# Two selective scans in a twelve-block decoder: other memories for decays and drives in the first, no drives by GpSimd in the second

## What was changed

In the first scan the decays move from three SBUF tiles to a ring of two pairs of PSUM banks (ScalarE writes them there), and the drives, of VectorE and GpSimd alike, go to one ring of three SBUF tiles instead of one pair of PSUM banks and one SBUF tile. The spread row of B moves to bank 6, and the side products have bank 7 alone instead of banks 5 to 7. In the second scan the decays (three SBUF tiles), the drives (one pair of PSUM banks) and the three side banks stay, but VectorE makes all 64 drives: GpSimd's share, its DMA loads and its tile go. The due tables of both stages are replaced.

```diff
-    SHARE = 4
-    def __init__(self, c, s, w, name, blocks, per_group, banks, ybanks, drive):
+    def __init__(self, c, s, w, name, blocks, per_group, share, banks, ybanks, decays, drives):
-        self.decay, self.drive = [s.sb(f"decay{n}", [P, 2, GT]) for n in range(3)], drive
+        self.decay, self.drive = decays, drives
-        self.bcol, self.offer, self.skip = [s.sb(f"bcol{n}", [P, GT]) for n in range(2)], s.sb("offer", [P, 2, GT]), ...
+        self.bcol, self.skip = [s.sb(f"bcol{n}", [P, GT]) for n in range(2 if share else 0)], ...
     def shared(self, N):
-        return N % self.SHARE == self.SHARE - 1
+        return self.share and N % self.share == self.share - 1
...
         # scalar, "decay"
-            if N >= 3:
-                act.wait_ge(*self.scanned.at(N - 3))
+            if N >= len(self.decay):
+                act.wait_ge(*self.scanned.at(N - len(self.decay)))
...
         # vector, "drive"
-            if N:
-                dve.wait_ge(*self.scanned.at(N - 2 if self.shared(N - 1) else N - 1))
+            if N >= len(self.drive):
+                dve.wait_ge(*self.scanned.at(N - len(self.drive)))
...
         # vector, "scan"
-            dve.tensor_tensor_scan(flat(self.state[N % 4]), flat(self.decay[N % 3]), flat(drive), 0.0, ...)
+            dve.tensor_tensor_scan(flat(self.state[N % 4]), flat(self.decay[N % len(self.decay)]), flat(self.drive[N % len(self.drive)]), 0.0, ...)
...
         # gpsimd, "offer"
-            if N >= self.SHARE:
-                pool.wait_ge(*self.scanned.at(N - self.SHARE))
+            if N >= len(self.drive):
+                pool.wait_ge(*self.scanned.at(N - len(self.drive)))
-            pool.tensor_tensor(self.offer[:, :, :], dtx[:, :, :], ...)
+            pool.tensor_tensor(self.drive[N % len(self.drive)][:, :, :], dtx[:, :, :], ...)
...
-MAMBA_BY_STEP = {"crow": -4.23, "brow": -2.01, "decay": -1.33, "drive": -0.7, "scan": -0.3, "sum": 0.94, "weigh": 5.35}
-MAMBA_BY_SHARE = {"bload": -5.49, "offer": 4.93}
-MAMBA_BY_UNIT = {"finish": 16.41}
-MAMBA_BY_GROUP = {... "inner": (-25.96, -24.39, -24.01, -21.78), ... "conv": (-23.78, -23.18, -22.88, -19.72), "gate": (-22.47, -21.63, -21.3, -19.14), ...}
+MAMBA_BY_STEP = {"brow": -1.86, "drive": -1.31, "decay": -0.65, "scan": -0.62, "crow": -0.01, "sum": 1.17, "weigh": 4.88}
+MAMBA_BY_SHARE = {"bload": -1.33, "offer": 5.36}
+MAMBA_BY_UNIT = {"finish": 16.63}
+MAMBA_BY_GROUP = {... "inner": (-24.99, -24.69, -21.85, -19.86), "gate": (-24.73, -22.65, -20.25, -18.87), "conv": (-24.63, -22.78, -20.89, -18.75), ...}
 def mamba(c, s, w, name, taps=4):
-    scan = Scan(c, s, w, name, NB, 32, c.banks[4:5], c.banks[0:2], c.twins[1])
+    scan = Scan(c, s, w, name, NB, 32, 4, c.banks[6:7], c.banks[0:2], c.twins[1:3], [s.sb(f"drive{n}", [P, 2, GT]) for n in range(3)])
-    side = Planned(s, "side", c.banks[5:8], ...)
+    side = Planned(s, "side", c.banks[7:8], ...)
...
-SSM_BY_STEP = {"brow": -1.7, "weigh": -1.61, "drive": -1.01, "crow": -0.46, "decay": -0.43, "scan": -0.41, "sum": 2.11}
-SSM_BY_SHARE = {"bload": -2.46, "offer": -1.97}
+SSM_BY_STEP = {"crow": -3.6, "decay": -1.9, "drive": -1.26, "scan": -0.84, "brow": -0.3, "weigh": -0.22, "sum": 1.97}
 def sequence_ssm(c, s, w, name, taps=3, rank=16):
-    scan = Scan(c, s, w, name, KC, 16, c.banks[4:5], c.banks[0:2], c.twins[1])
+    scan = Scan(c, s, w, name, KC, 16, 0, c.banks[4:5], c.banks[0:2], [s.sb(f"decay{n}", [P, 2, GT]) for n in range(3)], c.twins[1:2])
```

More of the change, by code:

```diff
@@ L1120 @@
 class Scan:
-    SHARE = 4
-    def __init__(self, c, s, w, name, blocks, per_group, banks, ybanks, drive):
-        self.c, self.blocks, self.per_group = c, blocks, per_group
+    def __init__(self, c, s, w, name, blocks, per_group, share, banks, ybanks, decays, drives):
+        self.c, self.blocks, self.per_group, self.share = c, blocks, per_group, share
         self.kept_rows = c.nc.dram_tensor(name + "_bc", (2, 2 * NSTATE, GT), F32, kind="Internal").ap()
         self.raw, self.select = w["select"], s.sb("select3", [6 * NSTATE, NSTATE, P], BF16)
-        self.decay, self.drive = [s.sb(f"decay{n}", [P, 2, GT]) for n in range(3)], drive
+        self.decay, self.drive = decays, drives
         self.state, self.ccol = [s.sb(f"state{n}", [P, 2, GT]) for n in range(4)], [s.sb(f"ccol{n}", [P, GT]) for n in range(4)]
-        self.bcol, self.offer, self.skip = [s.sb(f"bcol{n}", [P, GT]) for n in range(2)], s.sb("offer", [P, 2, GT]), s.sb("skip", [P, blocks, P])
+        self.bcol, self.skip = [s.sb(f"bcol{n}", [P, GT]) for n in range(2 if share else 0)], s.sb("skip", [P, blocks, P])
         self.mid, self.rest = s.sb("mid", [2 * NSTATE, GT], BF16), s.sb("rest", [2 * NSTATE, GT])
@@ L1144, in shared @@
     def shared(self, N):
-        return N % self.SHARE == self.SHARE - 1
+        return self.share and N % self.share == self.share - 1
     def fill(self, N):
-        return (self.SHARE - 1) * (N // self.SHARE) + N % self.SHARE
+        return (self.share - 1) * (N // self.share) + N % self.share if self.share else N
     def sync(self, what, N, bc, ready):
@@ L1158, in sync @@
                     sp.wait_ge(*self.cgot[last % 4].at(last // 4))
-                for last in range(end // self.SHARE - 2, end // self.SHARE):
-                    sp.wait_ge(*self.bgot[last % 2].at(last // 2))
+                if self.share:
+                    for last in range(end // self.share - 2, end // self.share):
+                        sp.wait_ge(*self.bgot[last % 2].at(last // 2))
             sp.dma_start(self.kept_rows[N % 2], bc[:, :]).then_inc(*self.kept.up(16))
@@ L1170, in sync @@
         elif what == "bload":
-            n, row = N // self.SHARE, N % 16
+            n, row = N // self.share, N % 16
             if n >= 2:
@@ L1221, in scalar @@
                 act.wait_ge(*ready)
-            if N >= 3:
-                act.wait_ge(*self.scanned.at(N - 3))
+            if N >= len(self.decay):
+                act.wait_ge(*self.scanned.at(N - len(self.decay)))
             for m in range(2):
-                t = act.activation(self.decay[N % 3][:, m, :], dt[:, m, :], ACT.Exp, scale=A[:, m, n:n + 1])
+                t = act.activation(self.decay[N % len(self.decay)][:, m, :], dt[:, m, :], ACT.Exp, scale=A[:, m, n:n + 1])
             t.then_inc(*self.decayed.up())
@@ L1232, in vector @@
                 dve.wait_ge(*ready)
-            if N:
-                dve.wait_ge(*self.scanned.at(N - 2 if self.shared(N - 1) else N - 1))
+            if N >= len(self.drive):
+                dve.wait_ge(*self.scanned.at(N - len(self.drive)))
             at = self.fill(N)
             dve.wait_ge(*self.brow.filled(at))
-            dve.tensor_tensor(self.drive[:, :, :], dtx[:, :, :], self.brow.bank(at)[:, :].unsqueeze(1).broadcast_to([P, 2, GT]),
+            dve.tensor_tensor(self.drive[N % len(self.drive)][:, :, :], dtx[:, :, :], self.brow.bank(at)[:, :].unsqueeze(1).broadcast_to([P, 2, GT]),
                               ALU.mult).then_inc(*self.brow.done(at))
@@ L1244, in vector @@
             if self.shared(N):
-                dve.wait_ge(*self.offered.at(N // self.SHARE))
-                drive = self.offer
+                dve.wait_ge(*self.offered.at(N // self.share))
             else:
                 dve.wait_ge(*self.brow.emptied(self.fill(N)))
-                drive = self.drive
-            dve.tensor_tensor_scan(flat(self.state[N % 4]), flat(self.decay[N % 3]), flat(drive), 0.0, ALU.mult, ALU.add).then_inc(*self.scanned.up())
+            dve.tensor_tensor_scan(flat(self.state[N % 4]), flat(self.decay[N % len(self.decay)]), flat(self.drive[N % len(self.drive)]), 0.0, ALU.mult, ALU.add).then_inc(*self.scanned.up())
     def gpsimd(self, what, N, dtx, ready):
@@ L1254, in gpsimd @@
         if what == "offer":
-            if N % 16 == self.SHARE - 1:
+            if N % 16 == self.share - 1:
                 pool.wait_ge(*ready)
-            if N >= self.SHARE:
-                pool.wait_ge(*self.scanned.at(N - self.SHARE))
-            n = N // self.SHARE
+            if N >= len(self.drive):
+                pool.wait_ge(*self.scanned.at(N - len(self.drive)))
+            n = N // self.share
             pool.wait_ge(*self.bgot[n % 2].at(n // 2))
-            pool.tensor_tensor(self.offer[:, :, :], dtx[:, :, :], self.bcol[n % 2][:, :].unsqueeze(1).broadcast_to([P, 2, GT]), ALU.mult).then_inc(*self.offered.up())
+            pool.tensor_tensor(self.drive[N % len(self.drive)][:, :, :], dtx[:, :, :], self.bcol[n % 2][:, :].unsqueeze(1).broadcast_to([P, 2, GT]), ALU.mult).then_inc(*self.offered.up())
         elif what == "weigh":
@@ L1273, in mamba_weights @@
             ("a_log", name + "_a_log", [P, NB, NSTATE], F32), ("select", "select", [6 * NSTATE, 2 * NSTATE], F32)]
-MAMBA_BY_STEP = {"crow": -4.23, "brow": -2.01, "decay": -1.33, "drive": -0.7, "scan": -0.3, "sum": 0.94, "weigh": 5.35}
-MAMBA_BY_SHARE = {"bload": -5.49, "offer": 4.93}
-MAMBA_BY_UNIT = {"finish": 16.41}
```

(34 more changed lines are left out.)

## The computation

```python
# L1_attn
xz = xn @ W_in;  x_inner, z = jnp.split(xz, 2, axis=-1)
x_conv = jax.nn.silu(causal_depthwise_conv(x_inner, conv_w, conv_b))
ssm = x_conv @ W_xproj
dt_raw, Bp, Cp = ssm[..., :1], ssm[..., 1:1 + D_STATE], ssm[..., 1 + D_STATE:]
dt = jax.nn.softplus(dt_raw @ W_dt + b_dt)
A_bar = jnp.exp(jnp.einsum('bsd,dn->bsdn', dt, -jnp.exp(A_log)))
B_bar = (dt * x_conv)[..., None] * Bp[:, :, None, :]
# per token: h = Ab * h + Bb; y = sum over states of h * c, plus D * x_conv; then y * silu(z) @ W_out
# L3_attn
A_bar = jnp.exp(-Delta[..., None] * A)
BX = (Delta * h)[..., None] * Bm[:, :, None, :]
_, states = jax.lax.associative_scan(comb, (A_bar, BX), axis=1)
y = jnp.einsum('blfn,bln->blf', states, Cm) + D * h
g = y * jax.nn.silu(h0)
```

## The kernel as it stood

| | before |
|---|---|
| median of 3 runs | 3886.33 us (3883.37 to 3897.04) |
| profiled execution | 3884.58 us, span 3883.2 us |
| busy: TensorE, VectorE, ScalarE, GpSimd | 3058.4, 2296.3, 1543.6, 1642.5 us |
| sums of both scans by TensorE (L1214) | 768 matmuls, the first at 1266.2 us, the last at 3467.0 us |
| mean granted TensorE clock | 0.905 |

### Profiler output for the unedited kernel

How to read it: one execution, slowest core, us unless ns; L and a number is a source line. 1 busy time by engine, 2 the same in 40 slices (tenths; PEclk the granted TensorE clock), 3 DMA queues, 4 the chain that set the end, 5 groups by cost and what they waited for, 6 DMA issues and landing times. The chain is left out here.

```text
span 3883.2 us, 52620 instructions
## 1 busy us (share of the span) xinstructions
PE 3058.4 (79%) x17435; PEld 1956.1 (50%) x17435; DVE 2296.3 (59%) x6354; ACT 1543.6 (40%) x3513; POOL 1642.5 (42%) x1169
## 2 busy tenths in 40 slices
PE   6989996878942877865899999478879667768798
PEld 4666665656621332322666666245656423235665
DVE  6998984374333898886244343544542259975553
ACT  4776763211212444431344444315612134426521
POOL 4777774103443888786122222300020157870020
PEclk8999998888976998988999999688969879889999
DMA  3000000202442222222000000111031222220000
GB/s 101 6 10 7 10 10 26 124 22 86 123 119 101 74 68 79 77 74 64 1 8 1 1 1 1 19 71 42 9 120 31 58 75 64 60 79 1 2 1 22
DMA packets 105943, 179.54 MB, mean 46 GB/s; under 512 B 32656, under 2 KB 62376, under 8 KB 102928
## 3 DMA queue, kind: packets, MB, share of 16 engines
q1 hardware_dynamic: 96128, 150.08, 11.9%
q0 software_dynamic: 9552, 26.10, 2.7%
HBM read 151.62 MB, written 24.51 MB: 45 GB/s over the span
## 5 line engine op out<-in xcount | busy, mean ns | idle before, releaser
L1265 POOL TENSOR_TENSOR L_attn_state<-L_attn_state,L_attn_ccol 128x1024 f32<-128x1024 f32 x192 | 533.2, 2791 | 114.5 <-DVE L_attn_state L1250 114.3
L1214 PE MATMUL bank<-L_attn_state,ident 128*128 128x512 f32 x768 | 430.0, 690 | 141.2 <-POOL L_attn_state L1265 140.3
L1225 ACT ACTIVATE L_attn_decay<-L_attn_dt,L_attn_A 128x512 f32<-128x512 f32 x384 | 253.4, 713 | 320.8 <-DVE L_attn_state L1250 291.1
L1214 PEld LDWEIGHTS bank<-L_attn_state,ident 128*128 128x128 f32 x768 | 155.1, 215 | 367.3 <-POOL L_attn_state L1265 224.8
L1250 DVE TENSOR_TENSOR_SCAN L_attn_state<-L_attn_decay,bank 128x1024 f32<-128x1024 f32 x144 | 328.7, 2283 | 14.4 <-ACT L_attn_decay L1225 1.0
L1107 POOL TENSOR_TENSOR L_xattn_prob<-L_xattn_prob,L_xattn_inv 128x1024 f32<-128x1024 f32 x64 | 121.2, 1893 | 408.5 <-DVE L_xattn_inv L1090 408.5
L1237 DVE TENSOR_TENSOR bank<-L_attn_dtx,bank 128x1024 f32<-128x1024 f32 x144 | 175.8, 1221 | 75.2 <-PE bank L1205 55.8
L2831 POOL TENSOR_TENSOR L_attn_t<-L_attn_t,L_attn_base 128x1024 f32<-128x1024 f32 x96 | 182.6, 1902 | 37.7 <-DVE L_attn_base L2780 36.9
L758 ACT ACTIVATE L_xattn_prob<-bank,L_xattn_top 128x128 f32<-128x128 f32 x512 | 142.3, 377 | 56.3 <-DVE L_xattn_top L807 56.0
L2835 POOL TENSOR_TENSOR L_attn_t<-L_attn_t 128x512 f32<-128x512 f32 x96 | 122.1, 1272 | 96.3 <-ACT L_attn_t L2639 96.3
L1032 ACT ACTIVATE L_xattn_prob<-L_xattn_masked,L_xattn_low 128x256 f32<-128x256 f32 x256 | 128.1, 506 | 83.5 <-DVE L_xattn_low L1085 83.5
(11 more groups left out here) (601 smaller groups left out, 7481.3 us busy)
## 6 DMA issues: line engine op xcount, KB each, us to landing
L_attn_ccol<-L_attn_bc SPq DMA_DIRECT2D x192, 256.0 KB, 3.2
L_ffn_ew<-in_L_ffn_experts SPq DMA_DIRECT2D x4, 3072.0 KB, 21.3
L_ffn_made<-L_ffn_yout SPq DMA_DIRECT2D x24, 512.0 KB, 3.0
L_attn_bcol<-L_attn_bc SPq DMA_DIRECT2D x48, 256.0 KB, 3.5
L_ffn_w<-in_L_ffn_w SPq DMA_DIRECT2D x4, 2048.0 KB, 14.6
L_xattn_ctx<-in_ctx_rows SPq DMA_DIRECT2D x3, 2048.0 KB, 8.4
L_ffn_rows<-L_ffn_xh SPq DMA_DIRECT2D x8, 512.0 KB, 2.9
L_ffn_made<-L_ffn_yout SPq DMA_DIRECT2D x11, 256.0 KB, 2.1
```

What stands on the lines that cost most here:

```text
L1214: t = pe.matmul(self.y[unit % len(self.y)][m][:, :], self.c.ident[:, :], self.state[N % 4][:, m, :], start=False, stop=n == 15)
L1225: t = act.activation(self.decay[N % 3][:, m, :], dt[:, m, :], ACT.Exp, scale=A[:, m, n:n + 1])
L1265: pool.tensor_tensor(state[:, :, :], state[:, :, :], self.ccol[N % 4][:, :].unsqueeze(1).broadcast_to([P, 2, GT]), ALU.mult).then_inc(*sel ...
```

## Measured

Faster: a run takes 0.72% less time than it did.

| | before | after |
|---|---|---|
| median | 3893.38 us (5 runs, 3883.37 to 3899.01) | 3862.95 us (5 runs, 3858.01 to 3868.31) |
| span of the profiled execution | 3883.2 us | 3859.8 us |

The ratio is 0.9928, with a 95% interval of 0.9909 to 0.9946: the kernel is 0.7% faster, 30 us by the medians.

The account below looks back on a forecast made before the run. VectorE and GpSimd together bound the first scan, VectorE alone the second. First scan 27 us less, second 5 us more: 22 us less than 3886, so 3864 us, with 8 chances in 10 for 3815 to 3915.

Parts of the forecast that it names:

- VectorE and GpSimd together pace the first scan: First scan: both engines set the pace, VectorE with scans of 2.28 us and drives of 1.22 us, GpSimd with weighings of 2.77 us.
- 8 us less on VectorE: First scan: the 32 scans reading decay and drive from SBUF fall from 2.53 to 2.28 us with the decay in PSUM.
- the weighings would shorten towards 2.35 us: First scan: GpSimd's weighings, mean 2.77 us, should shorten, as its other products of this size take 2.35 us.
- 34 us off VectorE's 67.6 us of waiting before the drives: First scan: the ring of three drives and the changed order remove half of VectorE's idle time before the drives.
- 15 us for one side bank instead of three: First scan: charge for fewer decay buffers and side banks, as TensorE must wait for each convolution before its next side product.
- 5 us more for the second stage: Second scan: 12 us more on VectorE for drives less scans, less perhaps 7 us for small operations held up less.
- VectorE's work alone sets the time there: Second scan: VectorE alone is the bound, being busy in 9 tenths or more of slices 33 and 34.
- the relief of its small operations: Second scan: a freer GpSimd holds up fewer of VectorE's small operations, perhaps 7 us less.
- 12 us of drives less scans: Second scan: 16 more drives on VectorE, 19.5 us, less 7.5 us from its shared scans.
- The 7.5 us for the scans: Second scan: VectorE's 16 shared scans fall from 2.75 to 2.28 us.

## Afterwards

### Why the prediction was right, and which of its steps missed

The kernel went from 3893 to 3863 us, where 3864 us had been forecast from 3886 us. The gain is made in two places and partly lost in a third. The steps of the first scan, from its first drive to its last add, fell by 48.8 us (569.8 to 521.0); the second stage fell by 11.7 us (376.1 to 364.4); the stretch ahead of the first drive grew by 28.8 us (56.8 to 85.6). The main cause, and the largest part that one edit accounts for, is that VectorE and GpSimd no longer keep each other out in the first scan; the new order of work comes next. With the new order of work and one side bank in place, moving only the decays of every fourth step from SBUF to PSUM, so that no scan read two SBUF operands, took 24.1 us off the steps (552.6 to 528.5) and 32 us off the median (part of the 32 us lies in blocks that the edit doesn't touch). Moving every other decay of the final kernel back into SBUF put 87 us on (521.0 to 608.4). The new order by itself took 15.7 us off the steps, the single side bank 1.5 us (within noise), and the longer ring of drives with the rest of the decays in PSUM the last 7.5 us.

The Trainium skill, page "SBUF — State Buffer", section "Who interferes with whom", says that a VectorE instruction with two SBUF inputs contends with a GpSimd instruction that reads SBUF, and that one with at most one SBUF input does not, as long as it is outside the modes in which VectorE uses both of its ports for one tensor. The traces agree: the weighings take 2.77 us where a quarter of the scans read two SBUF operands, 2.96 us where half of them do, and 2.35 us where none does.

Point by point:

- The prediction held that VectorE and GpSimd together pace the first scan, and that scans with the decay in PSUM would take 2.28 us instead of 2.53 us, 8 us less on VectorE. They took 2.27 us with the decays of every fourth step in PSUM (72.5 us for 32, 81.0 us before) and 2.28 us in the final kernel. Right.
- It held that the weighings would shorten towards 2.35 us. They took 2.354 us. Right.
- It took 34 us off VectorE's 67.6 us of waiting before the drives. 54.5 us went (13.1 us are left). The direction was right, the term too small. But a wait taken away is not time gained: the new order alone took 50 us of that idle time away (to 17.6 us) and shortened the steps by only 15.7 us: with the contention still there the shared scans rose from 2.53 to 2.91 us and VectorE waited elsewhere.
- It charged 15 us for one side bank instead of three, as stalls among the steps. This term was half its size and in the wrong place. With the bank count alone changed in that scan, the stretch ahead of the first drive grew from 56.6 to 85.5 us, 28.9 us, and the steps not at all (554.1 and 552.6 us). Among the steps the other engines have scans to do while one product waits for the bank. Ahead of the first drive there are none: a product, ScalarE's move, the three operations of a convolution, a second product, its move and the next product follow each other through the one bank, and the convolutions start 11.4, 11.4 and 9.5 us apart. About half of the 28.9 us is waiting. Another 12 us is TensorE itself, whose same 57 matmuls were busy for 39.2 us instead of 27.2 us: TensorE stood idle for 3.2 us ahead of each second product, and the mean granted clock was 0.62 instead of 0.71. The forecast had only the waiting.
- It forecast 5 us more for the second stage. It got 11.7 us shorter (376.1 to 364.4). Two steps failed. The first is that VectorE's work alone sets the time there. With the 16 drives taken from GpSimd and the old order kept, VectorE's busy time fell by 8.5 us (301.1 to 292.6), since the relief of its small operations was about 25 us and not 7 us; yet the stage took 390.2 us, 14.1 us more. That this is near the forecast's 12 us of drives less scans is luck: what grew was VectorE's idle time, from 75.0 to 97.6 us. (The 7.5 us for the scans rest on the 2.75 us mean of 13 of the 16; all 16 had 2.66 us, so 6.1 us.) The second is that the new order was taken as neutral there. It then won 25.8 us, with the idle time down to 70.3 us. The two can't be priced apart from each other: with 16 drives left to GpSimd the new order took 22.6 us more than the old one (at places for these drives that I had set).

So the sum for the two stages was 22 us less against 31.7 us less measured: 27 forecast and 20.0 measured in the first, and 5 more forecast and 11.7 less measured in the second. That the total came out within 1 us of the median is luck: the forecast was 22 us less than 3886 us, the measured change 30 us less than 3893 us, and the errors in the terms and in the starting point cancelled.

Two things stay open. In the second scan the new order with 16 drives left to GpSimd took 398.7 us, but with places for them that I had set, and 11.8 us of waiting for a row's DMA; so what the best order with GpSimd's help would take isn't known. And the granted TensorE clock in the steps of the first scan rose from 0.90 to 0.92 when the contention alone was taken away and is 0.94 in the final kernel, with TensorE's adds of the weighed states at 669, 642 and 635 ns; how much of the gain comes through these faster matmuls wasn't separated. The same holds for the second stage, where the clock was 0.86 before, 0.85 without GpSimd's drives in the old order and 0.90 in the final kernel.

### What to carry to other kernels

Where VectorE and GpSimd work side by side, look at how many operands each large VectorE instruction reads from SBUF: putting one of them in PSUM for 32 of 128 scans took 0.4 us off the mean weighing here and 24 us off the steps. Banks taken from side products for that are cheap among the steps but not in the stretch ahead of them, where nothing hides the round trip; measure the two stretches apart. And weigh a new order of issue as a change of its own: here it was worth 16 us in one scan and 26 us in the other, and with GpSimd's drives left in, at places set by hand, it cost 23 us there.

### What the runs showed of the hardware

The blocking goes both ways. In the kernel before, a weighing beside a scan of two SBUF operands is held up by as much as 2.0 us (4.366 us at most against 2.35 us), and such scans, started beside a weighing, take up to 4.259 us against 2.27 us. Small operations are hit in the same way, and not only those with two operands in SBUF. A cast that reads one tile waits as well; before, in the second stage:

```profile
3304.15 2.80 POOL L1261 TENSOR_TENSOR L_attn_offer<-L_attn_dtx,L_attn_bcol 128x1024 f32<-128x1024 f32 x1
...
3304.77 2.46 DVE L1195 CAST L_attn_parts<-L_attn_rest 32x512 bf16<-32x512 f32 x1
```

The cast takes 0.42 us elsewhere; it ended 0.28 us behind the end of GpSimd's drive. Eight operations on 128x4 numbers took VectorE 1.16 us each in the second stage before and 0.25 us after, and the subtraction and cast of 32x512 numbers 2.30 and 1.95 us before, 0.68 and 0.42 us after. In the kernel with half of the decays in SBUF the scans, weighings and drives together grew by about 180 us of busy time (74.0, 76.7 and 29.7 us) for 64 such scans, and the steps by 87 us: about half of it came out as time. ScalarE's exponentials write to PSUM a little faster than to SBUF, 683 against 714 ns for 128x512.
